# Selective scan: the softplus minimum as a capped exponential on ScalarE, and the middle part of B copied earlier

**Trace summary.** One profiled execution on the slowest core, in us unless ns is written; L12 is line 12 of the kernel. 1 busy time (PEld: TensorE's weight loads), 2 busy tenths in 40 slices (PEclk: granted clock), 3 DMA queues, 4 the chain that ended last, 5 costly groups with the idle time before them and its releaser, 6 DMA issues. The chain is left out here.

```text
span 22710.6 us, 270891 instructions
## 1 busy us (share of the span) xinstructions
PE 17960.7 (79%) x76616; PEld 9224.0 (41%) x76616; DVE 18963.9 (84%) x22819; ACT 12197.1 (54%) x25209; POOL 14509.1 (64%) x6461
## 2 busy tenths in 40 slices
PE   3999999989877777777777777777777777777777
PEld 2666666656433333332333332333333333333355
DVE  6777777764889999998998888999999888998966
ACT  1333333322137777666666665666666566666633
POOL 1222222212038888887888888888888888888832
PEclk9999999999988888888888888888888888888889
DMA  5000000025742222224444433233233343444367
GB/s 114 27 27 27 27 27 27 27 84 195 174 122 70 74 76 75 66 71 84 91 83 85 90 79 87 80 93 93 84 89 92 74 90 80 90 85 84 81 197 209
DMA packets 1862698, 1946.59 MB, mean 86 GB/s; under 512 B 1378877, under 2 KB 1700479, under 8 KB 1811073
## 3 DMA queue, kind: packets, MB, share of 16 engines
q1 hardware_dynamic: 1836800, 1819.19, 33.2%
q0 software_dynamic: 24576, 113.27, 1.3%
HBM read 1412.67 MB, written 519.64 MB: 85 GB/s over the span
## 5 line engine op out<-in xcount | busy, mean ns | idle before, releaser
L1586 PE MATMUL ybank<-prod,ident 128*128 128x384 f32 x18432 | 8379.2, 593 | 908.3 <-DVE yt L1897 898.5
L1828 POOL TENSOR_TENSOR prod<-state,cb 128x1152 f32<-128x1152 f32 x3072 | 7662.0, 2494 | 1723.0 <-DVE state L1886 1689.7
L1886 DVE TENSOR_TENSOR_SCAN state<-decay,carry,drive_b 128x1154 f32<-128x1154 f32 x3072 | 8036.8, 2616 | 422.2 <-DVE drive_b L1869 380.6
L1586 PEld LDWEIGHTS ybank<-prod,ident 128*128 128x128 f32 x18432 | 3990.0, 230 | 4730.3 <-issue 1711.6
L1676 ACT ACTIVATE decay<-delta,a_neg 128x384 f32<-128x384 f32 x9216 | 4959.4, 601 | 29.0 <-POOL delta L1798 23.1
L1869 DVE TENSOR_TENSOR drive_b<-du,bbank 128x1155 f32<-128x1155 f32 x3072 | 4195.5, 1366 | 417.7 <-issue 65.5
L1686 ACT ACTIVATE du<-carry 128x2 f32<-128x2 f32 x3072 | 631.1, 205 | 4050.6 <-DVE drive_b L1869 3884.1
L1577 PE MATMUL bbank<-bc,sel 96*128 96x384 bf16 x3072 | 1148.4, 374 | 1823.7 <-DVE drive_b L1869 1823.4
L343 POOL TENSOR_TENSOR a_centred<-a_xin,a_mean 96x3072 f32<-96x3072 f32 x48 | 323.9, 6749 | 3446.2 <-DMA a_xin<-x 3446.2
L1567 PE MATMUL pbank<-dts,dtw 25*128 25x384 f32 x2304 | 1177.9, 594 | 912.9 <-ACT relu L1641 879.9
L1577 PEld LDWEIGHTS bbank<-bc,sel 96*128 96x128 bf16 x3072 | 313.5, 102 | 3423.5 <-DVE drive_b L1869 2881.4
(11 more groups left out here) (163 smaller groups left out, 26383.4 us busy)
## 6 DMA issues: line engine op xcount, KB each, us to landing
cb<-c_rows SPq DMA_DIRECT2D x768, 768.0 KB, 8.0
u<-xc SPq DMA_DIRECT2D x96, 2304.0 KB, 18.9
ysum<-yt SPq DMA_DIRECT2D x96, 2304.0 KB, 10.8
yt<-ysum SPq DMA_DIRECT2D x72, 2304.0 KB, 21.6
c_rows<-xf SPq DMA_DIRECT2D x144, 480.0 KB, 12.8
s_xt<-x SPq DMA_DIRECT2D x12, 4608.0 KB, 29.1
a_xin<-x SPq DMA_DIRECT2D x48, 1152.0 KB, 6.9
x<-a_xin SPq DMA_DIRECT2D x48, 1152.0 KB, 5.6
```

The costliest lines, as they stand in the source:

```text
L1586: mm = pe.matmul(ybank[:, j, 0:LINE], ident[:, :], prod[n % 4][:, j, :], start=n == 0, stop=n == N - 1)
L1828: pool.tensor_tensor(prod[n % 4][:, :, :], state[n % 4][:, :, 0:LINE], cb[q % 2][:, n:n + 1, :].broadcast_to([128, NJ, LINE]), ALU.mult).t ...
L1886: sc = dve.tensor_tensor_scan(out=h, data0=a, data1=d, initial=carry[:, n, first:first + 1], op0=ALU.mult, op1=ALU.add)
```

**Timings so far.**

- time, median of 3 runs: 22734.47 us (22717.95 to 22749.61)
- profiled execution: 22712.34 us, span 22710.6 us
- VectorE (DVE) busy: 18963.9 us, 84% of the span
- TensorE (PE) busy: 17960.7 us, 79%
- GpSimd (POOL) busy: 14509.1 us, 64%
- ScalarE (ACT) busy: 12197.1 us, 54%

**Reference program.**

```python
delta = softplus(dts + delta_bias)          # dts: (B, K, Dn, L), K = 4 directions, Dn = 192
def step(h, inp):                           # h: (B, K, Dn, N), N = 8
    d, ut, bt, ct = inp
    h = exp(d[..., None] * A) * h + (d * ut)[..., None] * bt[:, :, None, :]
    y = einsum('bkdn,bkn->bkd', h, ct)
    return (h, y)
```

**Change tried.** Before, GpSimd forms min(e, 1/64) from e (`soft_low`). After, ScalarE forms the same value from |v|: a Relu of |v| - log 64 (`soft_cap`) and an exponential of the negated sum (`soft_low`). The first reads `tail` before the other exponential overwrites it. The positive part of v goes into the buffer of `delta` in place of a buffer of its own, so the first take of a step waits for the logarithm's last reading of `tail` (`log_low`) and for the decays that read the old `delta`, and no longer for `delta_ready`. The copy of B's middle part stands ahead of the first take. The softplus passes lie in other iterations of ScalarE's step, and GpSimd's product for the logarithm one iteration later.

```diff
--- before.py
+++ after.py
@@ -58,6 +58,7 @@
 NBC = 2 * B * N
 XR = NBC + B * R
 SPLIT = 1 / 64
+LOG_SPLIT = 4.1588830833596715
 C0, C1, C2 = 0.9999999708, -0.49996632, 0.327558
 GN_EPS = 1e-5
 
@@ -1311,8 +1312,7 @@
         low = sb("low", [128, NJ, LINE])
         high = sb("high", [128, NJ, LINE])
         ln_one = sb("ln_one", [128, 2])
-        consts = sb("consts", [128, 3])
-        relu = sb("relu", [128, NJ, LINE])
+        consts = sb("consts", [128, 4])
         bc3 = [sb(f"bc3_{i}", [3 * NBC, LINE], BF16) for i in range(4)]
         rest = sb("rest", [2 * NBC, LINE])
         dts = sb("dts", [XR + 1, LINE])
@@ -1392,6 +1392,7 @@
             def _(dve):
                 dve.memset(consts[:, 0:1], -SPLIT)
                 dve.memset(consts[:, 1:2], C1 / (2 * C2 ** 0.5))
+                dve.memset(consts[:, 3:4], -LOG_SPLIT)
                 dve.memset(consts[:, 2:3], C0 - C1 * C1 / (4 * C2))
                 dve.memset(ln_one[:, :], 1.0).then_inc(w_one, 1)
                 dve.memset(bbank[:, LINE:LINE + 1], 1.0)
@@ -1429,7 +1430,7 @@
 
         ready = sem("ready")
         sp_waited = sem("sp_waited")
-        pool_waited = sem("pool_waited")
+        low_set = sem("low_set")
         u_in = [sem(f"u_in{i}") for i in range(2)]
         y_in = [sem(f"y_in{i}") for i in range(2)]
         y_out = [sem(f"y_out{i}") for i in range(2)]
@@ -1635,17 +1636,34 @@
                 def take(it, q, j):
                     s = at(it, q)
                     if j == 0 and later(s):
-                        act.wait_ge(delta_ready, s)
+                        act.wait_ge(log_low, s)
+                    if j == 0 and later(s, 2):
+                        act.wait_ge(decay_ready, s * N - N)
                     act.wait_ge(dt_done, s * NJ + j + 1)
                     act.activation(tail[:, j, :], pbank[:, 0:LINE], ACT.Abs)
-                    act.activation(relu[:, j, :], pbank[:, 0:LINE], ACT.Relu).then_inc(dt_taken, 1)
+                    act.activation(delta[q % 2][:, j, :], pbank[:, 0:LINE], ACT.Relu).then_inc(dt_taken, 1)
+
+                def soft_cap(it, q):
+
+                    act.wait_ge(dt_taken, (at(it, q) + 1) * NJ)
+                    if later(at(it, q)):
+                        act.wait_ge(delta_ready, at(it, q))
+                    act.activation(low[:, :, :], tail[:, :, :], ACT.Relu, bias=consts[:, 3:4]).then_inc(low_set, 1)
 
                 def soft_exp(it, q):
-                    act.wait_ge(dt_taken, (at(it, q) + 1) * NJ)
+                    act.wait_ge(low_set, at(it, q) + 1)
                     act.activation(tail[:, :, :], tail[:, :, :], ACT.Exp, scale=-1.0).then_inc(soft_ready, 1)
+
+                def soft_low(it, q):
+
+                    act.wait_ge(low_set, at(it, q) + 1)
+                    act.activation(low[:, :, :], low[:, :, :], ACT.Exp, scale=-1.0,
+                                   bias=consts[:, 3:4]).then_inc(low_ready, 1)
 
                 def soft_high(it, q):
                     act.wait_ge(soft_ready, 2 * at(it, q) + 1)
+                    if later(at(it, q)):
+                        act.wait_ge(log_ready, at(it, q))
                     act.activation(high[:, :, :], tail[:, :, :], ACT.Relu, bias=consts[:, 0:1]).then_inc(high_ready, 1)
 
                 def soft_quad(it, q):
@@ -1654,6 +1672,8 @@
                     act.wait_ge(high_ready, at(it, q) + 1)
                     act.activation(tail[:, :, :], low[:, :, :], ACT.Square, scale=C2 ** 0.5,
                                    bias=consts[:, 1:2]).then_inc(quad_done, 1)
+
+                def soft_lead(it, q):
                     act.wait_ge(quad_done, at(it, q) + 1)
                     act.activation(tail[:, :, :], tail[:, :, :], ACT.Identity,
                                    bias=consts[:, 2:3]).then_inc(quad_ready, 1)
@@ -1709,10 +1729,13 @@
                 middle(0, 0)
                 for j in range(NJ):
                     take(0, 0, j)
+                soft_cap(0, 0)
                 soft_exp(0, 0)
+                soft_low(0, 0)
                 soft_high(0, 0)
+                soft_quad(0, 0)
                 soft_ln(0, 0)
-                soft_quad(0, 0)
+                soft_lead(0, 0)
                 soft_full(0, 0)
                 front(0, 1)
                 decays(0, 0, 0)
@@ -1722,7 +1745,7 @@
                 middle(0, 1)
                 for j in range(NJ):
                     take(0, 1, j)
-                soft_exp(0, 1)
+                soft_cap(0, 1)
 
                 def step(it, q, last, before):
                     one, two = ahead(it, q, 1, last), ahead(it, q, 2, last)
@@ -1740,20 +1763,24 @@
                         elif before:
                             carry_out(*before, n + N - 2)
                         if one and n == 0:
+                            soft_exp(*one)
+                            soft_low(*one)
+                        if one and n == 1:
                             soft_high(*one)
-                            soft_ln(*one)
-                        if one and n == 1:
                             soft_quad(*one)
                         if one and n == 2:
-                            soft_full(*one)
+                            soft_ln(*one)
+                            soft_lead(*one)
                         if two and n == 3:
                             front(*two)
+                        if one and n == 3:
+                            soft_full(*one)
+                        if two and n == 5:
+                            middle(*two)
                         if two and n >= 5:
                             take(*two, n - 5)
-                        if two and n == 5:
-                            middle(*two)
                         if two and n == 7:
-                            soft_exp(*two)
+                            soft_cap(*two)
                         if turn == 0 and q % SUBS == 0 and n >= 2 and n < 2 + NJ:
                             start_sums(it, q, n - 2)
 
@@ -1773,14 +1800,6 @@
                     pool.wait_ge(carry_done, at(0, 0) * N + N)
 
                 pool.memset(carry[:, :, :], 0.0).then_inc(ready, 1)
-
-                def soft_low(it, q):
-                    s = at(it, q)
-                    pool.wait_ge(soft_ready, 2 * s + 1)
-                    if later(s):
-                        pool.wait_ge(delta_ready, s)
-                    pool.sem_inc(pool_waited, 1)
-                    pool.tensor_scalar(low[:, :, :], tail[:, :, :], SPLIT, None, ALU.min).then_inc(low_ready, 1)
 
                 def soft_log(it, q):
                     pool.wait_ge(quad_ready, at(it, q) + 1)
@@ -1795,7 +1814,7 @@
                 def deltas(it, q):
 
                     pool.wait_ge(log_ready, at(it, q) + 1)
-                    pool.tensor_tensor(delta[q % 2][:, :, :], relu[:, :, :], low[:, :, :], ALU.add).then_inc(delta_ready, 1)
+                    pool.tensor_tensor(delta[q % 2][:, :, :], delta[q % 2][:, :, :], low[:, :, :], ALU.add).then_inc(delta_ready, 1)
 
                 def delta_u(it, q):
                     i = q // SUBS % 2
@@ -1809,7 +1828,6 @@
                                                v, ALU.mult)
                     m.then_inc(du_ready, 1)
 
-                soft_low(0, 0)
                 soft_log(0, 0)
                 soft_sum(0, 0)
                 deltas(0, 0)
@@ -1817,8 +1835,6 @@
 
                 def step(it, q, last, before):
                     one = ahead(it, q, 1, last)
-                    if one:
-                        soft_low(*one)
                     for n in range(N):
                         g = at(it, q) * N + n
                         pool.wait_ge(scan_done, g + 5)
@@ -1828,7 +1844,7 @@
                         pool.tensor_tensor(prod[n % 4][:, :, :], state[n % 4][:, :, 0:LINE],
                                            cb[q % 2][:, n:n + 1, :].broadcast_to([128, NJ, LINE]),
                                            ALU.mult).then_inc(prod_done, 1)
-                        if one and n == 1:
+                        if one and n == 2:
                             soft_log(*one)
                         if one and n == 3:
                             soft_sum(*one)
```

**Estimate beforehand.** The prediction took VectorE to set the pace in the 384-step scan, with its one large hole before split_low. It summed 22734 - 490 (hole) + 5 (ScalarE's fuller iterations 2 and 3) to about 22250 us, range 22190 to 22390 us.

**Outcome.** Run time stayed within half a per cent, up by 0.38%.

The changed kernel took 22830.35 us (median of 6 runs, 22806.85 to 22852.95), the kernel before 22746.0 us beside it (22717.95 to 22765.0). The ratio is 1.0038, 95% interval [1.0025, 1.0051]: 84 us slower, where 22250 us was predicted. The profiled execution has a span of 22805.2 us, against 22710.6 us.

What follows compares the result with a forecast made beforehand.

Steps and rivals of the forecast that it cites:

- the hole goes nearly whole: VectorE's wait before split_low, 490.5 us over 384 steps, nearly vanishes once ScalarE's copy precedes a take freed from deltas.
- the 906 us that the prediction put on them as its rival: ScalarE's two passes landing on the path feeding drive products: 384 x 2.36 us, ending about 23150 us; chance of slower 0.05.
- GpSimd's lost minimum: On GpSimd, the minimum of 3.12 us a step goes; counted as nothing because GpSimd was waiting for VectorE anyway.

**Why the prediction was wrong.**

**What was predicted.** VectorE idled 490.5 us, 1.28 us in each of 384 steps, before the last difference for B (`split_low`), and the idle time was put down to ScalarE's copy of B's middle part. With the copy moved ahead of the first take, the kernel was to fall from 22734 us to 22250 us. It rose by 84 us, ratio 1.0038 [1.0025, 1.0051].

**The step that failed: "the hole goes nearly whole".** The prediction took the wait for ScalarE for the whole of what held VectorE there. The wait did go, from 490.5 to 51.3 us, but `split_low` went from 1.28 to 2.61 us at the same time: together they were 983 us and became 1055 us. This is the main cause of the outcome: nothing was gained. `split_low` has both inputs in SBUF, and it does not run beside GpSimd's product of the states with C of iteration 5 ("product 5"), which runs just then. In 747 of 752 steps of the two kernels it ends 0.41 to 0.42 us after that product, whenever it starts, and in the other five as long after another GpSimd instruction; where GpSimd runs nothing it took 0.55 us. The wait for ScalarE lay inside this longer one and set nothing. With the copy moved up alone in the kernel before, the time stayed (ratio 0.9998 [0.9988, 1.0007]): 439 us of waiting became 432.5 us of duration. With `deltas`, GpSimd's sum for the next step's delta, put behind product 5, and nothing altered on VectorE and ScalarE, `split_low` fell from 2.61 to 1.43 us. With one of its two inputs replaced by zeros in PSUM (the kernel then leaves out part of B) it took 0.55 us, and the changed kernel 22137 us (ratio to the kernel before 0.9740 [0.9724, 0.9756]). The Trainium skill says as much on the page "SBUF — State Buffer", section "Who interferes with whom": a VectorE instruction with two SBUF inputs contends with a GpSimd instruction that reads SBUF, and the one issued second blocks until the first is done. By that rule `split_low` waits for the product, and the traces agree, with 2.61 us for two inputs in SBUF and 0.55 us for one.

**The warning stood in the trace.** The profile put the hole down to the semaphore that came last, ScalarE's. But the other difference for B, `split`, of the same size with one input in PSUM, took 547 ns in the kernel before, and `split_low` 1283 ns:

```profile
L1851 DVE TENSOR_TENSOR rest<-pbank,bc 32x384 f32<-32x384 f32 x384 | 210.1, 547 | 160.7 <-ACT crow L1628 149.1
```

The 736 ns between them were a second wait, which the profile shows as duration. When the first wait fell by 439 us, this one grew by 511 us.

**Where the 84 us came from.** The loss has two small causes. The product for the logarithm, moved from GpSimd's iteration 1 to 2, pushes product 3 and so product 5 back: in one step of the trace product 3 started 0.41 us behind its scan, and 0.08 us behind it in the kernel before. It costs 0.37 us a step in direction 0, 0.40 us in direction 2 and next to nothing in directions 1 and 3. With that product and the pass that feeds it put back, the changed kernel took 22767 us, 63 us less. And ScalarE stood 12.3 us at the jump back to the start of its loop in direction 1 instead of 6.3 us, with VectorE waiting 6.3 us, ten times. With 32 small copies ahead of that loop, which shift its code, VectorE's wait vanished and the kernel took 22778 us, 53 us less. The two together, 116 us, are more than the 84 us lost: elsewhere VectorE idled less with the change, 27 us before it takes y out of `ybank` and 13 us before its scans. They were not undone together in one run.

**What was right.** ScalarE's two added passes (the cap and its exponential) did not land on the path: the 906 us that the prediction put on them as its rival did not come. With the product for the logarithm put back and all passes in, the directions 0 and 2 took as long as in the kernel before, within 3 us of 3707. GpSimd's lost minimum was rightly counted as nothing: its idle time before the products rose from 1723 to 3108 us. And ScalarE's copy would have been the wait that counts, had GpSimd not been in the way: with the zeros in PSUM in both kernels the change brings 22465.54 - 22136.89 = 329 us. There it takes 496.8 - 51.6 = 445 us of waiting away; 66 us come back before the drive products and 32 us before VectorE takes y out of `ybank`; no run shows what part of these is due to the passes.

**What stays open.** Why the jump costs more at one place of the code than at another was not tried beyond the one shift. A kernel that keeps the real operand of `split_low` in PSUM was not built, so 22137 us is not a time that the full computation has reached.

**What to carry to other kernels.**

An instruction's duration can hold a wait. Before a wait is counted as gain, compare the instruction behind it with one of like shape (here 1283 against 547 ns), and look for what else ends a constant time before it ends (here 0.41 us after a GpSimd instruction, in every variant with both inputs in SBUF). A VectorE instruction with both inputs in SBUF on the critical path is to be placed by GpSimd's schedule, or given one input in PSUM; and when a GpSimd instruction is moved between iterations, ask which one it now stands in front of.

**What the runs showed of the hardware.**

The blocking goes both ways. Where `deltas` followed product 5 and `split_low` was waiting, `deltas` grew from 2626 to 2924 ns on GpSimd. In the four steps of the changed kernel where `split_low` was issued early and ended behind `deltas`, product 5 took 2.8 us in place of 2.5 us. VectorE's drive products and scans, which read one of their two large inputs from PSUM, kept 1366 and 2616 ns in every run, beside GpSimd's products or not.

ScalarE's jump back to the start of its loop in direction 1 stood 6.3 us in the kernel before, 12.3 us in the changed one, and about 6 us again there with 32 instructions of shift. On one of the queues that carry instructions, packets of 8192 bytes start during such a jump. One jump of the changed kernel (11012.5 to 11024.7 us), one of the kernel before (10977.5 to 10983.8 us) and one with the shift (11061.3 to 11067.5 us); queue, packets, MB, share:

```profile
q14 instruction: 3, 0.02, 0.7%
```

```profile
q14 instruction: 1, 0.01, 0.5%
```

```profile
q14 instruction: 1, 0.01, 0.6%
```

The counts are the same in all ten jumps of each kernel: three packets where it stands 12.3 us, one where it stands about 6 us. The Trainium skill, page "Runtime: NRT & Kernel Launch", section "Instruction fetch mechanics", says that a taken branch to code outside the loaded window waits for its fetch; the trace agrees so far that the time is spent at the jump, with such packets under way, more of them where it is longer, and no run here shows how many of them ScalarE waited for.
